# Host-made transposed layouts for the shared part of a routed FFN kernel, and the first expert's weight split moved from GpSimd to ScalarE and VectorE

## The edit

The host also hands in x, `fc1_w`, `fc2_w`, the parts' weights and the biases with the contracted dimension first, so the shared part no longer transposes them on TensorE; ScalarE and VectorE split them from SBUF instead of PSUM, `fc1` in four quarters that are loaded one by one. The natural rows of `fc2` are still loaded for the folding, ahead of the turned ones, and all of the folding but the second batch's follows chunks 5 to 7 of unit 0. The split of expert 0's weights is taken from GpSimd: in each of the units 2 to 5 ScalarE copies a quarter of each matrix and VectorE subtracts it. The chunks' bias vectors come turned; those of the logits are spread from one column by VectorE. ScalarE's and VectorE's loops over the shared units, and GpSimd's over the scatters, are written out. The expert part stays as it is.

```diff
+            def load_fc1(g):
+                at = slice(2 * g * P, (2 * g + 2) * P)
+                sp.dma_start(fc1t[:, :, at], fc1_turned[:, :, at]).then_inc(fc1_landed[g], 16)
+
+            load_fc1(0)
             load_x(0)
-            sp.dma_start(fc1raw[:, C // 2:C, :], fc1_rows[:, C // 2:C, :]).then_inc(fc1_landed[1], 16)
-
+            for g in range(1, C // 2):
+                load_fc1(g)
             sp.dma_start(fc2raw[:, 0, :], fc2_w[0:P, :]).then_inc(fc2_landed[0], 16)
             sp.wait_ge(tok_landed, 16)
-            for b in range(B):
-                which = sp.value_load(tok_sb[0:1, b:b + 1], min_val=0, max_val=NCOND - 1)
+            which = [sp.value_load(tok_sb[0:1, b:b + 1], min_val=0, max_val=NCOND - 1) for b in range(B)]
+
+            def load_exp(b):
+                sp.dma_start(expt[:, b], exp_turned[bass.ds(which[b], 1)].rearrange("a p c s -> p (a c) s")
+                             ).then_inc(expt_landed[b], 16)
+
+            def load_fold(b):
+
                 sp.dma_start(fc2raw[0:SHARED - P, 1 + b, :], fc2_w[P:SHARED, :]).then_inc(fc2_landed[b], 16)
                 sp.dma_start(fc2raw[SHARED - P:P, 1 + b, :],
-                             exp_w[bass.ds(which, 1)].rearrange("a q h -> (a q) h")).then_inc(fc2_landed[b], 16)
+                             exp_w[bass.ds(which[b], 1)].rearrange("a q h -> (a q) h")).then_inc(fc2_landed[b], 16)
+
+            load_fold(0)
+            load_x(1)
+            sp.dma_start(fc2t[:, :, :], fc2_turned[:, :, :]).then_inc(fc2t_landed, 16)
+            load_exp(0)
...
-            sp.wait_ge(set_tr, 2 * KD)
+            sp.wait_ge(set_lo, C // 2)
             load_raw(0, 0)
-            sp.wait_ge(fc2_landed[1], 32)
-
+            load_x(2)
+            sp.wait_ge(fold_mm, 7)
+            load_raw(0, 1)
...
-            def split_first(m):
-                hi, lo = ((w1s[:, h].rearrange("p k f -> p (k f)") for h in range(2)) if m == 0 else
-                          (w2s[:, 0, h].rearrange("p c d -> p (c d)") for h in range(2)))
-                hold(raw_landed[m], 16)
-                for n in range(PIECES):
-                    part = slice(n * KD * F // PIECES, (n + 1) * KD * F // PIECES)
-                    nc.gpsimd.tensor_scalar(hi[:, part], wraw[m][:, 0, part], 1.0, 0.0, ALU.mult, ALU.add
-                                            ).then_inc(w_hi[m], 1)
-                for n in range(PIECES):
-                    part = slice(n * KD * F // PIECES, (n + 1) * KD * F // PIECES)
-                    hold(w_hi[m], n + 1)
-                    done = nc.gpsimd.tensor_tensor(lo[:, part], wraw[m][:, 0, part], hi[:, part].bitcast(F32),
-                                                   ALU.subtract)
-                done.then_inc(w_ready[m], 2 - m)
-
-            split_first(0)
-            split_first(1)
...
             def fold_router(n, half):
 
-                pe.wait_ge(bias_ready, 2)
+                if half == 0:
+                    pe.wait_ge(fc2_landed[max(n - 1, 0)], 32 if n == 2 else 48)
+                if n == 0 and half == 0:
+                    pe.wait_ge(small_landed, 32)
                 for c in range(half * C // 2, (half + 1) * C // 2):
                     mm = nc.tensor.matmul(FOLD[:, (n * C + c) * E:(n * C + c + 1) * E], fc2raw[:, n, c * P:(c + 1) * P],
                                           wg_sb[:, min(n, 1), :], start=True, stop=True)
                 mm.then_inc(fold_mm, 1)
 
             def fold_bias():
-
+                pe.wait_ge(bias_ready, 1)
...
-                    if not back:
-                        if c == 3:
-                            pe.wait_ge(set_lo, 2 * KD)
-                        if 2 <= c < 2 + C // 2:
-                            turn_fc2(c - 2)
-                        if c == 3:
-                            turn_cbias()
-                        if 4 <= c < 6:
-                            fold_router(0, c - 4)
-                        if 6 <= c < 8:
-                            fold_router(1, c - 6)
-                        if c == 7:
-                            fold_bias()
+                    if not back and 5 <= c < 7:
+                        fold_router(c - 5, 0)
+                        fold_router(c - 5, 1)
+                    if not back and c == 7:
+                        fold_bias()
                     if c == LAG and not route and back:
-                        pe.wait_ge(set_lo, 2 * KD + C // 2)
+                        pe.wait_ge(set_lo, C // 2 + 4)
                         pe.wait_ge(fold_ready, 1)
-                    if not route and back and c in (2, 4):
-                        turn_fc2(C // 2 + c // 2 - 1)
-                    if not route and back and 4 <= c < 6:
-                        fold_router(2, c - 4)
-                    if c == 3 and not last:
-                        turn_x(v + 1)
+                    if not route and back and 5 <= c < 7:
+                        fold_router(2, c - 5)
+                    if c == LAG and route and q:
...
+                        pe.wait_ge(set_lo, C // 2 + 6)
+                        pe.wait_ge(fold_ready, 2)
...
-            keep_clock(3)
-            pe.wait_ge(ident_ready, 1)
-            for h in range(2):
-                pe.wait_ge(fc1_landed[h], 16)
-                for k in range(KD):
-                    turn_setup([fc1raw[:, 4 * h + t, k * P:(k + 1) * P] for t in range(4)])
-                if h == 0:
-                    turn_x(0)
-
-            pe.wait_ge(small_landed, 64)
-            nc.tensor.transpose(rL[:, 0:C + E * C], brow[:, :], ident[0:C + E * C, 0:C + E * C]).then_inc(bias_tr, 1)
-            pe.wait_ge(set_lo, KD)
+            keep_clock(5)
...
+            def hi_x(v, parity):
+                act.wait_ge(x_landed, v * 16 + 16)
                 wait_past(act, s1_done, C * (v - 1))
-                dst = xT[:, parity if isinstance(parity, int) else bass.ds(parity, 1), 0]
-                if not isinstance(parity, int):
-                    dst = dst.rearrange("p o k t -> p (o k) t")
-                nc.scalar.activation(dst[:, :, 0:n_rows], xps[:, :, 0:n_rows], ACT.Copy).then_inc(xhi_done, 1)
+                nc.scalar.activation(xT[:, parity, 0, :, 0:UNIT], xcols, ACT.Copy).then_inc(xhi_done, 1)
...
+            def fc1_hi(g):
+                act.wait_ge(fc1_landed[g], 16)
+                at = slice(2 * g * P, (2 * g + 2) * P)
+                nc.scalar.activation(fc1T[:, 0, :, at], fc1t[:, :, at], ACT.Copy).then_inc(set_hi, 1)
+
+            def fc2_hi(n):
+                act.wait_ge(fc2t_landed, 16)
+                nc.scalar.activation(fc2_part(0, n), fc2_raw(n), ACT.Copy).then_inc(set_hi, 1)
+
+            fc1_hi(0)
+            hi_x(0, 0)
+            fc1_hi(1)
+            act.wait_ge(small_landed, 32)
...
+            def split_first_hi(m, n):
+
+                act.wait_ge(raw_landed[m], 16)
+                if m == 0:
+                    at = bass.ds(n * (2 * P), 2 * P)
+                    dst = w1s[:, 0, :, at]
+                    src = wraw[0][:, 0, :].rearrange("p (k f) -> p k f", k=KD)[:, :, at]
+                else:
+                    at = bass.ds(n * (2 * D), 2 * D)
+                    dst = w2s[:, 0, 0].rearrange("p c d -> p (c d)")[:, at]
+                    src = wraw[1][:, 0, at]
+                nc.scalar.activation(dst, src, ACT.Copy).then_inc(w_hi[m], 1)
...
-                            act.wait_ge(bias_tr, 2)
-                            nc.scalar.activation(cbT[:, :, :, :].rearrange("p b k t -> p (b k t)"), rL[:, :], ACT.Copy
-                                                 ).then_inc(bias_ready, 1)
-                        if 2 <= c < 2 + C // 2:
-                            setup_hi(fc2_part(0, c - 2))
+                        if c in (1, 3):
+                            fc1_hi(2 + c // 2)
                         if c == 7:
-                            logit_hi(0)
-                    if isinstance(v, int) and v == 1:
-                        if c in (2, 4):
-                            setup_hi(fc2_part(0, C // 2 + c // 2 - 1))
-                        if c == 6:
-                            logit_hi(1)
+                            fc2_hi(0)
+                            fc2_hi(1)
+                    if isinstance(v, int) and v == 1 and c == 1:
+                        logit_hi(0)
+                    if isinstance(v, int) and v == 2 and c == 0:
+                        logit_hi(1)
+                    if 2 <= v < NV - 2 and c in (0, 5):
+                        split_first_hi(c // 5, v - 2)
...
+            def fc1_lo(g):
+                dve.wait_ge(set_hi, g + 1)
+                at = slice(2 * g * P, (2 * g + 2) * P)
+                nc.vector.tensor_tensor(fc1T[:, 1, :, at], fc1t[:, :, at], fc1T[:, 0, :, at].bitcast(F32), ALU.subtract
+                                        ).then_inc(set_lo, 1)
+
+            def fc2_lo(n):
+                if n < 2:
+                    dve.wait_ge(set_hi, C // 2 + n + 1)
+                else:
```

(158 more changed lines are left out.)

109 lines of the change are left out of this document (31 added, 78 removed).

## The program it belongs to

```python
h = gelu(einsum('bnd,hd->bnh', x, fc1_w) + fc1_b, approximate=False)
shared = einsum('bnh,sh->bns', h, fc2_w) + fc2_b
expert_x = einsum('bnh,bph->bnp', h, experts_w[indices]) + experts_b[indices][:, None, :]
y = concatenate([shared, expert_x], axis=-1)          # B, N, 256

S = sigmoid(y @ Wg)                                   # 8 logits
G, I = top_k(S, 2)
h = gelu(einsum('nd,edf->enf', y, W1) + b1[:, None, :])   # tanh form
z = einsum('enf,efd->end', h, W2) + b2[:, None, :]
out = x + einsum('ne,end->nd', combine(G, I), z)
```

## Where the time went without the edit

| what | value |
| --- | --- |
| median of 3 timed runs | 409.36 us (407.52 to 409.83) |
| the profiled execution | 407.79 us, span 406.1 us, mean granted clock 0.963 |
| TensorE (PE) busy | 364.2 us (90%) |
| VectorE (DVE) busy | 227.6 us (56%) |
| ScalarE (ACT) busy | 243.9 us (60%) |
| GpSimd (POOL) busy | 119.6 us (29%) |
| chain that ended last | PE 75%, DMA 7%, issue 5%, SP queue 3%, DVE 3%, ACT 2% |

### Its profile

How to read it: one execution, slowest core, us unless ns; L and a number is a source line. 1 busy time by engine, 2 the same in 40 slices (tenths; PEclk the granted TensorE clock), 3 DMA queues, 4 the chain that set the end, 5 groups by cost and what they waited for, 6 DMA issues and landing times.

```text
span 406.1 us, 11420 instructions
## 1 busy us (share of the span) xinstructions
PE 364.2 (90%) x2995; PEld 357.4 (88%) x2996; DVE 227.6 (56%) x630; ACT 243.9 (60%) x524; POOL 119.6 (29%) x108
## 2 busy tenths in 40 slices
PE   7899899999987786499999699999999999999950
PEld 6899899999987785499999699999999999999940
DVE  3444855565657455346677755557645544666530
ACT  4745556656631075467789776788776667687500
POOL 2250742223335100041131542113433113305251
PEclk9989989999998999599999999999999999999995
DMA  7964114121112585832648673236632232303042
GB/s 234 416 272 129 30 55 157 55 77 54 55 55 98 171 240 176 290 67 52 169 118 239 153 191 64 55 53 179 145 66 53 53 58 34 66 0 39 1 53 26
DMA packets 33353, 45.66 MB, mean 112 GB/s; under 512 B 2762, under 2 KB 29714, under 8 KB 33170
## 3 DMA queue, kind: packets, MB, share of 16 engines
q1 hardware_dynamic: 25072, 35.28, 26.8%
q0 software_dynamic: 7584, 9.85, 15.0%
q10 hardware_dynamic: 674, 0.24, 0.4%
HBM read 31.87 MB, written 15.59 MB: 117 GB/s over the span
## 4 chain that ended last, share of the span: by engine, by line
PE 75%; DMA 7%; issue 5%; SPq 3%; DVE 3%; ACT 2%; POOL 1%; ACTq 1%; POOLq 0%; DVEq 0%
PE hps L634 23%; PE yps L642 22%; PE yps L471 12%; PE hps L460 10%; PE xps L480 3%; DMA raw<-in_L_ffn_W 3%; DMA cbias<-in_L_cond_experts_b 2%; PE yps L585 1%; PE hps L585 1%; ACT g L871 1%; DMA expert_rows<-fill 1%; PE rL L526 1%; DMA out_rows<-ysb,yidx 1%; POOL out_rows L443 1%; SPq L323 1%
## 5 line engine op out<-in xcount | busy, mean ns | idle before, releaser
L932 DVE TENSOR_TENSOR hT<-g,hT 128x256 fp32r<-128x256 f32 (+1 forms) x200 | 91.4, 460 | 103.3 <-ACT hT L874 67.9
L634 PE MATMUL hps<-xT,w1s 128*128 (+1 forms) x816 | 134.8, 301 | 15.5 <-issue 7.7
L634 PEld LDWEIGHTS hps<-xT,w1s 128*128 128x128 f32 x816 | 115.4, 190 | 18.7 <-issue 17.0
L642 PE MATMUL yps<-w2s,hT 128*128 (+1 forms) x888 | 128.3, 283 | 0.5 <-DVE hT L932 0.5
L428 POOL DMA_INDIRECT out_rows<-ysb,yidx x39 | 64.7, 1658 | 189.6 <-DVE yidx L1177 182.6
L642 PEld LDWEIGHTS yps<-w2s,hT 128*128 128x128 f32 x888 | 116.7, 190 | 0.7 <-DVE hT L932 0.7
L871 ACT ACTIVATE g<-hps,biasT 128x256 f32<-128x256 f32 (+1 forms) x136 | 68.4, 503 | 54.5 <-PE hps L634 51.0
L874 ACT ACTIVATE hT<-g 128x256 fp32r<-128x256 f32 (+1 forms) x136 | 61.1, 450 | 4.3
L471 PE MATMUL yps<-fc2T,hT 128*128 (+1 forms) x384 | 58.4, 294 | 1.3 <-DVE rows L955 1.3
L460 PE MATMUL hps<-xT,fc1T 128*128 128x256 f32 x384 | 56.7, 287 | 0.1
L471 PEld LDWEIGHTS yps<-fc2T,hT 128*128 128x128 f32 x384 | 51.6, 194 | 1.8 <-issue 1.7
(11 more groups left out here) (135 smaller groups left out, 247.2 us busy)
## 6 DMA issues: line engine op xcount, KB each, us to landing
raw<-in_L_ffn_W SPq DMA_DIRECT2D x16, 1024.0 KB, 5.9
xu<-expert_rows SPq DMA_DIRECT2D x17, 397.5 KB, 3.2
expert_rows<-fill SPq DMA_DIRECT2D x8, 397.5 KB, 5.2
xu<-in_x SPq DMA_DIRECT2D x8, 256.0 KB, 2.8
raw<-in_L_cond_fc_w SPq DMA_DIRECT2D x3, 512.0 KB, 6.1
b2bc<-in_L_ffn_b SPq DMA_DIRECT2D x1, 1024.0 KB, 12.4
out_rows<-ysb,yidx POOLq DMA_INDIRECT x39, 3.9
raw<-in_L_cond_fc_w SPq DMA_DIRECT2D x2, 256.0 KB, 7.0
```

The source lines that it names most:

```text
L634: mm = nc.tensor.matmul(hps[:, c % 2, 0:n_rows], w1s[:, a, k, c * P:(c + 1) * P], xT[:, bass.ds(v % 2, 1), b, k, 0:n_rows], start=(n == 0) ...
L642: mm = nc.tensor.matmul(yps[:, j, 0:D], hT[:, a, c, j * P:(j + 1) * P], w2s[:, bass.ds(slot, 1), b, c, :], start=(c == 0 and n == 0), stop ...
L932: nc.vector.tensor_tensor(hT[:, 1, c, 0:n_rows], g[:, c, 0:n_rows], hT[:, 0, c, 0:n_rows].bitcast(F32), ALU.subtract).then_inc(hsplit_done, 1)
```

## Timing with the edit

Run time went up by 1.1%.

The changed kernel takes 412.01 us (median of 8 runs, 410.28 to 415.06), the kernel before 408.4 us beside it (8 runs, 406.66 to 409.83). The ratio is 1.0108, with a 95% interval of 1.0077 to 1.0139: slower by 1.1%, where 395 us were forecast. The profiled execution of the changed kernel is its longest, 415.06 us with a span of 413.4 us; the profile before is of a run of 407.79 us. The medians differ by 3.6 us, so about half of the 7.3 us between the two spans is not typical.

The account below looks back on a forecast made before the run. TensorE was taken to limit the running shared part, loads and setup work the opening; 8 + 1.3 + 2.2 + 3.3 - 0.5 = 14.3 us of gain, nearly all kept, gave about 395 us, range 389 to 402 us.

Parts of the forecast that it names:

- the opening: Before the first stage 2, limited by loads and setup work: stage 2 forecast at 18.5 us, a gain of 8 us.
- should only start earlier: Expert part: not touched by the change, so forecast only to start earlier, with nearly all of the gain kept through it.
- split by about 7 us: Start of the opening: without transposes, the first quarter of fc1 and unit 0 of x split by about 7 us.
- made unit 0 ScalarE's: Unit 0 in the opening: ScalarE's Gelus and copies set its time, near 11 us; VectorE's last low parts and folded logits follow.
- the turned fc2 landing underneath: Unit 0 in the opening: the turned fc2 lands during ScalarE's work of near 11 us.
- The forecast's own way to a slower kernel: Late weights stall ScalarE and VectorE, stage 2 at about 30 us, expert 0's quarters cost more: 418 us; slower given 0.02.
- the quarters of expert 0: ScalarE and VectorE, units 2 to 5: fit idle time, 0.5 us charged; in the slower case some 3 us per unit.
- Unit 1 without its transposes: Unit 1 of the shared part: two fc2 transposes and one of x leave, a gain of 1.3 us.
- The routing without GpSimd beside it: Unit 0's routing: without GpSimd's subtraction of w2 over it, VectorE's long operations stop delaying TensorE, 3.3 us back.
- The five units after: Units 2 to 6 of the shared part: five transposes of x leave, 5 x 0.44 = 2.2 us.

## Looking back

### Why the prediction was wrong

**The forecast was 395 us, 14.3 us of gain; the kernel became 1.1% slower (ratio 1.0108, 1.0077 to 1.0139).** Two steps failed, one for the gain that did not come and one for the loss that did. The gain is missing because of the opening: its first stage 2 was put at 18.5 us and came at 31.55 us, 13 of the 18 us between the forecast and the measured change. That the kernel is slower than before, and not merely as fast, is mainly the place of TensorE's code.

**The main cause of the loss is the place of TensorE's code.** The changed kernel has about 140 instructions fewer on TensorE ahead of the expert part, whose own code is the same. The trace shows TensorE standing with nothing to wait for ahead of chunk 3 of the first expert unit, 2.98 us where the kernel before had 0.82 us, and of the second, 8.71 us after 7.53 us; those chunks are where its loop over the units is entered and where it goes round for the first time. Two edits that put idle products ahead of the expert part, and take about as many out of the idle loop there, separate this from the change itself. With 118 idle instructions put ahead of the expert code of the kernel before, a gap of 3.57 us appeared and that kernel took 1.0078 of its time (1.0045 to 1.0111), 0.8% slower without any part of the change. With the code of the changed kernel moved back by 138 idle instructions the ratio fell from 1.0108 to 1.0027 (0.9986 to 1.0068), which can't be told from the kernel before; the fall of 0.8% is known to about 0.5%. The prediction said that the expert part "should only start earlier"; from its first product to the end it took 269.7 us in the changed kernel's profile, which is of its slowest run, and 262.6 us before.

The place is not all of it. The changed kernel with its code moved back took 265.1 us for that stretch, still 2.5 us more than before; and with the code where the change put it, a variant of the changed kernel (fc1 in contiguous blocks) took 267.3 us and the kernel before, shifted, 265.1 us. What the changed kernel loses there besides, 2.2 to 2.5 us, is more than the 1.6 us that its shared part had gained, and was not isolated.

The gaps go with single packets of one instruction queue (q8, 16 KB each). In the eight traces of this case TensorE has thirteen such gaps, six in the first unit and seven in the second, and a packet of q8 ends inside every one of them, 1.4 to 1.9 us before the end of the gap in the first unit and 2.6 to 2.9 us before it in the second. Where the packet had ended before the chunk was due there is no such gap: in the kernel before at 146.5 us, ahead of the first unit's chunk at 148.17 us, and with idle products in the opening at 162.1 us, ahead of the second unit's at 165.08 us. That the queue is TensorE's is inferred from these times. The Trainium skill, in "Runtime: NRT & Kernel Launch", section "Instruction fetch mechanics", says that code is refilled in blocks of 16 KiB, which are 256 instructions, in sequence, and that a taken branch to a block that isn't held stalls until the block is fetched; by that rule, the trace agrees with the size of the packets, and the gaps lie where the loop branches. By its figure, 118 instructions more cut the code nearly as 140 fewer do (an estimate).

**How long such a gap lasts depends on what the DMA queues hold, but only in part.** With expert 3's 2 MB issued only after the gap, in the changed kernel it fell from 8.71 to 4.75 us and the ratio to 1.0036 (0.9994 to 1.0079). The traces show where: the packet started 4.8 us after the gap had begun, and with those loads held back 1.1 us after it. The same in the kernel before took the gap from 7.53 to 6.38 us and left the time as it was (0.9989, 0.9954 to 1.0025). What lies between the packet's end and the first product was not isolated, nor why the first gap of the moved-back code stayed at 2.22 us.

**The opening was forecast 8 us faster and is 4.9 us slower: the first stage 2 starts at 31.55 us, not at 18.5 us, before at 26.61 us.** The start was right (split by about 7 us was the forecast; the first product is at 7.08 us). The step that failed is the one that made unit 0 ScalarE's, near 11 us, with "the turned fc2 landing underneath" and the folded logits just behind: the loads were taken as free, and so was TensorE's folding, which can only begin when the natural rows have landed. Those rows, in use at 12.38 us before, are waited for until 17.73 us. Their bytes and those ahead of them are the same as before, 2.3 MB; the last of them was issued 2.7 us later (7.27 us, before 4.59) and took 2.7 us longer to land (10.4 us, before 7.7). Unit 1's x, which ScalarE splits ahead of unit 0's fifth chunk, is waited for until 18.45 us, the turned fc2 until 21.86 us. From 17.73 us to stage 2 TensorE never stands: 40 folding products and four chunks took 14.0 us, at half clock, which it had come to while it starved. With idle products in the gaps the clock stayed up and the same work took 7.6 us; stage 2 still began at 30.15 us, against 30.65 to 32.49 us in three traces with the changed kernel's opening, 4.5 us of idle products among that work. Without those that held TensorE at the end it would have been about 29.2 us, an estimate from VectorE's last part, ready at 29.24 us. So of the 4.9 us about 2.3 are the half clock and about 2.6 the late loads themselves, and the half clock too follows from the waits for loads; even at full clock the opening would have been over 10 us behind the forecast. With fc1 in contiguous blocks stage 2 began at 29.71 us, and the time did not fall (1.016, 1.0115 to 1.0205). No kernel was run with the natural rows issued sooner or the doubled loads left out, so the late loads are read from the traces and not shown by an edit. The forecast's own way to a slower kernel named this, stage 2 at about 30 us; its 418 us also charged 12 us for the quarters of expert 0, which cost nothing, and had no gaps of code.

**The steps behind the opening came out right in sum in these two traces, one of them with the help of an untypical stretch.** Unit 1 without its transposes: 1.5 us (from first stage 2 to unit 0's logits, 13.86 to 12.33 us), forecast 1.3. The routing without GpSimd beside it: 3.0 us (15.73 to 12.75 us), forecast 3.3; in two other traces with GpSimd's split that interval was 13.74 and 13.91 us, at full clock where this one fell to 0.83, so 1 us is nearer to the usual gain and this term of the sum was about 2 us too large. The five units after: 60.94 to 58.90 us, 2.0 us, forecast 2.2. The quarters of expert 0 on ScalarE and VectorE cost nothing that shows: the intervals of the units with them are 11.8 us each, as are those of the units without. The 6.5 us so gained paid back the opening's 4.9 us and left 1.6 us at the end of the shared part; nothing of it was left at the first expert product (143.67 us, before 143.47 us).

### What to carry to other kernels

Where loads set the opening, work taken from TensorE is no gain until the loads are shorter too: list what each first operation waits for, with bytes and issue times, before charging an engine for the stretch. And a change that removes instructions ahead of a loop moves the loop's code: look for gaps with the releaser "issue" at the loop's entry and at its first return, before and after, and try the kernel with the code shifted by idle instructions before a difference of 1% is given to the change itself. Idle products that keep the clock up stand in the engine's way too: take their time out of the chain before the clock's price is read from such a run.

### What was not expected of the hardware

Moving one and the same loop of TensorE by 118 instructions made a program slower by 0.8% (0.45% to 1.11%), through a new gap of 3.57 us; moving it by 320 instructions, with the idle products in the opening, took away an 8.71 us gap and made another one 4.11 us long. TensorE, which had waited for loads, stayed at half clock (0.50) up to about 32 us although it was busy all the time from 20 to 30 us, with folding products of 8 columns among its work. And the stalls of TensorE of 2.2 us and more with no releaser but "issue", in the first two expert units, each have a 16 KB packet of an instruction queue in them; bulk loads ahead of that packet put it off, from 1.1 to 4.8 us after the gap's start.
